# A windowed attention layer with a routed expert layer: shorter warm-up of TensorE, one V chunk in halves, the expert clamp ahead of the heads, and another order of the read-back

## The chip, the cores and the metric

The kernel runs on one core of a Trainium2 chip. The metric is the time of one execution on the device, in microseconds. The engines are called as in the profile: PE is TensorE (PEld its weight loads), ACT is ScalarE, DVE is VectorE, POOL is GpSimd, SP is SyncE, which here issues most of the DMAs.

## The reference

Two sequences of 512 tokens with 512 features are normalised without weights, then go through an attention layer and an expert layer; both results are added to the input.

```python
xn = (x - mean(x)) / sqrt(var(x) + 1e-5)              # (2, 512, 512)
q, k, v = xn @ wq.T, xn @ wk.T, xn @ wv.T             # 32 q heads, 8 kv heads, of 128
s = q @ k.T / sqrt(128), masked to j <= i and i - j < 64
attn = softmax(s) @ v, heads joined, @ wo.T
logits = xn @ W_gate + b_gate                         # 8 experts, the 2 best per token
ffn = mean over the 2 experts e of relu(xn @ W_e[e] + b_e[e])
out = x + attn + ffn
```

## The kernel before, in words

**Precision.** Every matrix operand is held as two halves: a high half, which ACT makes by a cast (`hi`, line 553 of the helper), and a low half, the rest, which POOL (`lo`, L428) or DVE (`w_lo`, L723; `xlo`, L763) makes by a subtraction. A product is three matmuls per 128 rows of the contraction: hi x hi, hi x lo, lo x hi (`product`, L986).

**Front.** The 1024 rows of x are 8 tiles of 128. DVE takes the statistics (`sums`, `variance`, `inverse`) and writes the normalised tile to `ring` (`xn`, L757). PE transposes it (`x_transposed`, L1032), ACT casts the transposed tile to `xT_hi` (`x_hi_half`, L580), DVE subtracts for `xT_lo`. The V weights come in four chunks v0 to v3 into four slots of `stage`; their halves lie in the buffers `w_e` (v0, v1) and `w_o` (v2, v3). ACT casts all four; the low halves of v0 and v2 are POOL's, those of v1 and v3 DVE's. Sixteen value products (`values(n)`) of one tile of x with half of the V weights follow; each is cast by ACT (`v_hi_half`, L571), subtracted by DVE (`v_lo_half`, L717) and written by SP to `v_rows` in DRAM, through four slots `v_new` that are used in turn, so the fifth cast waits for the first write. Between them lie the routing of the tokens and the first k and q products. Ahead of the first transposes PE runs 40 transposes of a constant (`WARM`), and 10 (`WARM // 4`) behind the second tile's transposes.

**Passes.** Eight passes `g`, one per kv head with its four q heads, each of ten steps `s`. Step s computes the scores of unit s (128 queries), the transposes of the softmax of unit s-1, the output product `p_out` of unit s-2 and the heads `p_o` of unit s-1, in that order on PE, with the k and q items of the coming pass between them. In each pass up to three tiles of 128 routed rows go through their expert: POOL gathers them, PE transposes them in steps 1, 3, 5 and multiplies them in steps 2, 4, 7 (`Y_STEP`); DVE adds the bias (L965), ACT clamps (Relu with scale 0.5, L677) into `y`, and POOL adds them by an indirect DMA to `y_rows` in DRAM (L506), for which it waits for the clamp. The clamp waits for the bias add and for the landing of the scatter before it. The heads of the step are cast by ACT (`oT_hi`, L670) and subtracted by DVE (`oT_lo`, L901). The last pass has two expert tiles, in steps 2 and 4.

**End.** SP waits for the last scatter and reads `y_rows` back in eight tiles into `stage` (L384); POOL adds them to `acc` (L535), tiles 6 and 7 first (`SUM_FIRST`), then 0 to 5; DVE adds the output products of the last pass to `acc` (L884), for tiles 6 and 7 behind POOL's sum, for the others ahead of it; SP stores tile after tile from 0 to 7 (L388).

The order on each engine is the order of the program text, written out by hand; every engine runs its own list, and semaphores join them.

Of the kernel before, what the change touches and what calls it, by code (L numbers as in the profile page):

```python
# [53 lines left out]
V_ORDER = [(0, 0), (1, 0), (0, 1), (1, 1)] + [(t, h) for t in range(2, T) for h in range(2)]  # L54
VS = 4
SUM_FIRST = [6, 7]
WARM = 40
FREE = 1


# [4 lines left out]
def tile_at(steps, step, last):  # L65

    c = steps.get(step)
    return None if c is None or (last and c >= ML) else c
# [6 lines left out]

def pre_count(name):

    mine = [c for c in PRE if (c in VEC) == (name in VEC)]
    return mine.index(name) + 1


def pre_arrived(name):

    return 16 * sum(SLOT[c] == SLOT[name] for c in PRE[:PRE.index(name) + 1])
# [11 lines left out]
def build(nc, x, wq, wkv, wo, wg, bg, we, be, out):  # L96
# [14 lines left out]
    with ctx:  # L111
# [154 lines left out]
        def unit(g, u):  # L266
            return FREE + g * T + u
# [7 lines left out]
        def _(sp):  # L275
# [104 lines left out]

            sp.wait_ge(y_added, 16 * (NZ + MT))
            sp.wait_ge(w_split, split_count(G - 1, "e1b", True))
            for t in range(T):
                sp.dma_start(y_in[:, t, :], y_rows[t * P:(t + 1) * P, :]).then_inc(x_in[t], 16)  # L384
            for t in range(T):
                sp.wait_ge(summed, T if t in SUM_FIRST else len(SUM_FIRST) + t + 1)
# [151 lines left out]
        def _(act):  # L538
# [5 lines left out]
            for n in range(2):  # L544
                hi_of[f"q{n}"] = w_q[0][:, 2 * n:2 * n + 2, :, :].rearrange("p a k m -> p (a k m)")
                hi_of[f"o{n}"] = w_o[0][:, 2 * n:2 * n + 2, :].rearrange("p k m -> p (k m)")
                for c in range(MP):
                    hi_of[f"e{c}{'ab'[n]}"] = w_e[0][:, 2 * n:2 * n + 2, :].rearrange("p k m -> p (k m)")

            def hi(name, count):  # L550

                act.wait_ge(w_in[SLOT[name]], count)
                nc.scalar.copy(hi_of[name], staged(name)).then_inc(v_whole if name in VEC else w_hi, 1)  # L553
# [35 lines left out]
            root(0)  # L589
            hi("v0", pre_arrived("v0"))  # L590
            x_hi_half(0)
            hi("v1", pre_arrived("v1"))
            x_hi_half(1)
            hi("v2", pre_arrived("v2"))
            hi("v3", pre_arrived("v3"))
# [37 lines left out]
            def a_pass(g, last):  # L633
                for s in range(STEPS):
                    mine = items_in(s, last)
                    ahead = int(s in OUT_AHEAD)
                    for half, i in mine[:ahead]:
                        item(g, half, i)
                    if 1 <= s <= T:
                        act.wait_ge(pt_mm, unit(g, s))  # L640
                        nc.scalar.copy(pT[0][:, :, :, :].rearrange("p j h q -> p (j h q)"),  # L641
                                       p_pt[:, :]).then_inc(pt_hi, 1)
                    if s in X_EARLY:
                        rows_hi(g, s, last)
                    if s == 0:
                        act.wait_ge(y_mm, tile(g, 0))
                        for name in ("e0a", "e0b"):
                            hi(name, arrived(g, name, last))
                    if s == 1:
                        act.wait_ge(out_mm, unit(g, 0))  # L650
                        for name in ("o0", "o1"):
                            hi(name, arrived(g, name, last))
                    if s < T:

                        act.wait_ge(s_max, unit(g, s + 1))
                        for c in range(4):
                            e = nc.scalar.activation(pr[:, s % 2, c, :], pr[:, s % 2, c, :], ACT.Exp,  # L657
                                                     bias=nmax[:, s % 2, c:c + 1], scale=1.0,
                                                     accum_out=rsum[:, s % 2, c:c + 1])
                        e.then_inc(p_exp, 1)  # L660
                    for half, i in mine[ahead:]:
                        item(g, half, i)
                    if s == 4 and not last:
                        for name in FIRST[1:]:
                            hi(name, arrived(g, name))
                    if s not in X_EARLY:
                        rows_hi(g, s, last)
                    if 1 <= s <= T:
                        act.wait_ge(o_mm, unit(g, s))
                        nc.scalar.copy(oT[0][:, :, :].rearrange("p h (c q) -> p c h q", c=4),  # L670
                                       p_o[:, :].rearrange("p (c h q) -> p c h q", c=4, h=HG)).then_inc(o_hi, 1)
                    if tile_at(Y_STEP, s, last) is not None:

                        c = Y_STEP[s]
                        act.wait_ge(y_bias, tile(g, c) + 1)
                        act.wait_ge(y_added, 16 * NZ + g * (16 * MP) + 16 * c)
                        nc.scalar.activation(y[:, :], p_y[:, :], ACT.Relu, scale=0.5).then_inc(y_relu, 1)  # L677
                    if s in (2, 4) and tile_at(Y_STEP, {2: 4, 4: 7}[s], last) is not None:

                        act.wait_ge(y_mm, tile(g, s // 2))  # L680
                        for name in (f"e{s // 2}a", f"e{s // 2}b"):
                            hi(name, arrived(g, name, last))
                    if s == 3 and not last:
                        act.wait_ge(item_mm, nth(g, 1, 1))
                        hi("k", arrived(g, "k"))
# [6 lines left out]
        def _(dve):  # L692
# [27 lines left out]
            def w_lo(c):  # L720

                dve.wait_ge(v_whole, pre_count(f"v{c}"))
                nc.vector.tensor_tensor(v_slice(w_v[c // 2][1], c), staged(f"v{c}"), F(v_slice(w_v[c // 2][0], c)),  # L723
                                        ALU.subtract).then_inc(v_split, 1)

            def sums(t):

                dve.wait_ge(x_in[t], 16)
                nc.vector.bn_stats(stats[:, t, :], acc[:, t, :]).then_inc(dve_chain, 1)
                chain[0] += 1  # L730
# [29 lines left out]
            def xlo(t):  # L760
                dve.wait_ge(ln_hi, t + 1)
                at = slice(t * P, (t + 1) * P)
                nc.vector.tensor_tensor(xT[1][:, :, at], p_ln[t % 4][:, :].rearrange("p (k c) -> p k c", k=KC),  # L763
                                        F(xT[0])[:, :, at], ALU.subtract).then_inc(ln_lo, 1)
# [5 lines left out]
            xn(0)  # L770
            xn(1)
            xlo(0)
            xlo(1)
            w_lo(1)
            w_lo(3)
            v_lo_half(0)
            sums(2)
# [198 lines left out]
        def _(pe):  # L976
# [12 lines left out]
            def cut(halves, *index):  # L989
                return halves[0][index], halves[1][index]  # L990
# [24 lines left out]
            def values(n):  # L1015

                t, h = V_ORDER[n]
                pe.wait_ge(ln_lo, t + 1)
                if t == 0:
                    pe.wait_ge(w_split, pre_count(f"v{2 * h}"))  # L1020
                    pe.wait_ge(v_split, pre_count(f"v{2 * h + 1}"))
                if n >= 2:
                    pe.wait_ge(v_out, n - 1)
                product(p_item[n % 2][:, :], [(cut(xT, A, k, slice(t * P, (t + 1) * P)), cut(w_v[h], A, k, A))
                                              for k in range(KC)]).then_inc(v_mm, 1)

            def x_transposed(t):
                pe.wait_ge(ln_xn, t + 1)
# [10 lines left out]
                nc.tensor.transpose(p_item[1][:, 0:P], ident[:, :], ident[:, :])  # L1039
            x_transposed(0)  # L1040
            x_transposed(1)
            for _ in range(WARM // 4):
                nc.tensor.transpose(p_item[1][:, 0:P], ident[:, :], ident[:, :])
            values(0)
            values(1)
# [177 lines left out]
```

## Time and profile before

| | us |
|---|---|
| median of three runs (lowest, highest) | 678.6 (677.49, 680.32) |
| the profiled execution, its own time | 675.49 |
| span of the profiled execution, first to last instruction | 673.6 |
| PE busy | 660.4 |
| DVE, ACT, POOL busy | 394.5, 341.6, 304.6 |

The span is the time between the first and the last instruction of the profiled execution; its own time holds a little more on both sides. Busy is the time in which an engine worked, idle time in brackets behind a row of the timeline is what lay before it on its engine, with what ended it. Durations of the rows come from this one execution, so a sum of them is to be held against its time first and against the median after that.

### The profile page before, as it was taken

The page shows a single profiled execution, that of the slowest core. Times are in us where ns is not written, and L with a number is a line of the kernel's source. Part 1 is how long each engine was busy: PE and PEld are TensorE (multiplying, and loading weights), DVE is VectorE, ACT ScalarE, POOL GpSimd, SP SyncE. Part 2 cuts the span into 40 slices and gives each one's busy share as a digit, 9 for nine tenths or more (in the row PEclk, how much of TensorE's full clock was granted, in tenths as well). Part 3 has the DMA queues.
Part 4 walks back from the last instruction along what each step waited for, and adds up shares of the span by engine and source line. Part 5 has one row for each costly group of instructions (what it writes and reads, how often), then busy time and mean ns, then how long its engine had stood idle before and what let it go on. Part 6 is the DMA issues. An engine that isn't in the chain of part 4 may idle for free.

```text
span 673.6 us, 11366 instructions
## 1 busy us (share of the span) xinstructions
PE 660.4 (98%) x3586; PEld 566.6 (84%) x3586; DVE 394.5 (59%) x769; ACT 341.6 (51%) x893; POOL 304.6 (45%) x282
## 2 busy tenths in 40 slices
PE   7999999999999999999999999999999999999995
PEld 6787888888888888888888888888888888888884
DVE  5746267644765367645775366635765376635773
ACT  4332366535663367526664267536664367526551
POOL 5082156522680257423680257424671248324415
PEclk9999999999999999999999999999999999999999
DMA  8776936327360636327360636337360737236144
GB/s 295 262 271 251 252 132 189 90 48 253 93 190 0 170 138 200 77 66 240 105 172 0 179 128 209 67 75 233 109 168 1 201 113 221 48 91 218 33 98 168
DMA packets 64865, 98.56 MB, mean 146 GB/s; under 512 B 5840, under 2 KB 36560, under 8 KB 64848
## 3 DMA queue, kind: packets, MB, share of 16 engines
q1 hardware_dynamic: 59072, 83.92, 39.0%
q0 software_dynamic: 5776, 14.42, 10.3%
q8 instruction: 9, 0.15, 0.1%
q14 instruction: 8, 0.07, 0.0%
HBM read 77.09 MB, written 21.23 MB: 146 GB/s over the span
## 4 chain that ended last, share of the span: by engine, by line
PE 87%; issue 4%; POOL 2%; DMA 2%; DVE 1%; SPq 1%; ACT 1%; POOLq 0%; DVEq 0%; ACTq 0%
PE p_item L986 35%; PE p_out L1168 15%; PE p_y L986 9%; PE p_out L1172 8%; PE p_o L986 6%; PE p_scores L1127 5%; PE p_pt L1140 4%; PE p_scores L1129 2%; PE p_y L1153 1%; POOL acc L535 1%; DMA v_rows<-qT_lo 1%; DMA stage<-in_we 1%; PE p_item L1039 1%; PE p_scores L1061 1%; POOL w_e_lo L428 1%
## 5 line engine op out<-in xcount | busy, mean ns | idle before, releaser
L428 POOL TENSOR_TENSOR w_e_lo<-stage,w_e_hi 128x1024 fp32r<-128x1024 f32 x47 | 120.4, 2766 | 100.2 <-ACT w_e_hi L553 100.2
L657 ACT ACTIVATE ring<-ring,nmax 128x96 f32<-128x96 f32 x256 | 93.0, 369 | 28.1 <-DVE nmax L933 28.1
L986 PE MATMUL p_item<-xT_hi,w_q_hi 128*128 128x512 f32 x256 | 103.5, 404 | 0.0
L1168 PE MATMUL p_out<-w_o_hi,oT_hi 128*128 128x512 f32 x256 | 102.4, 400 | 0.8 <-ACT oT_hi L670 0.8
L1168 PE MATMUL p_out<-w_o_lo,oT_hi 128*128 128x512 f32 x256 | 100.0, 391 | 0.0
L986 PE MATMUL p_item<-xT_lo,w_q_hi 128*128 128x512 f32 x256 | 100.0, 391 | 0.0
L986 PE MATMUL p_item<-xT_hi,w_q_lo 128*128 128x512 f32 x256 | 100.0, 391 | 0.0
L434 POOL TENSOR_TENSOR carry<-iota_e 128x1 f32<-128x1 f32 x69 | 21.3, 309 | 173.9 <-ACT y L677 163.5
L670 ACT CAST oT_hi<-p_o 128x512 fp32r<-128x512 f32 x64 | 37.5, 587 | 115.3 <-PE p_o L986 115.3
L711 DVE TENSOR_TENSOR qT_lo<-p_item,qT_hi 128x512 fp32r<-128x512 f32 x64 | 43.9, 689 | 69.2 <-ACT qT_hi L563 69.1
L884 DVE TENSOR_TENSOR acc<-p_out,acc 128x512 f32<-128x512 f32 x64 | 44.0, 688 | 55.9 <-PE p_out L1172 55.9
L1172 PE MATMUL p_out<-w_o_hi,oT_lo 128*128 128x512 f32 x256 | 68.6, 390 | 0.0
L563 ACT CAST qT_hi<-p_item 128x512 fp32r<-128x512 f32 x64 | 37.0, 581 | 49.9 <-PE p_item L986 49.9
L1127 PE MATMUL p_scores<-kT,qT_hi 128*128 128x192 f32 x256 | 59.2, 302 | 0.0
L641 ACT CAST pT_hi<-p_pt 128x512 fp32r<-128x512 f32 x64 | 37.8, 590 | 41.6 <-PE p_pt L1140 41.6
L901 DVE TENSOR_TENSOR oT_lo<-p_o,oT_hi 128x512 fp32r<-128x512 f32 x64 | 44.0, 688 | 24.3 <-ACT oT_hi L670 24.3
L1129 PE MATMUL p_scores<-kT,qT_lo 128*128 128x96 f32 x256 | 57.7, 231 | 0.0
L986 PEld LDWEIGHTS p_item<-xT_hi,w_q_lo 128*128 128x128 f32 x256 | 48.1, 188 | 10.7
L1172 PEld LDWEIGHTS p_out<-w_o_hi,oT_lo 128*128 128x128 f32 x256 | 48.1, 188 | 10.5
L1168 PEld LDWEIGHTS p_out<-w_o_hi,oT_hi 128*128 128x128 f32 x256 | 48.1, 188 | 10.1 <-DVE acc L884 0.9
L1168 PEld LDWEIGHTS p_out<-w_o_lo,oT_hi 128*128 128x128 f32 x256 | 48.1, 188 | 9.4
L986 PE MATMUL p_o<-pT_hi,v 128*128 128x256 f32 x256 | 56.0, 282 | 0.0
(175 smaller groups left out, 1493.1 us busy)
## 6 DMA issues: line engine op xcount, KB each, us to landing
stage<-in_we SPq DMA_DIRECT2D x46, 512.0 KB, 4.2
stage<-in_wq SPq DMA_DIRECT2D x16, 512.0 KB, 4.4
v<-v_rows SPq DMA_DIRECT2D x32, 256.0 KB, 3.2
stage<-in_wo SPq DMA_DIRECT2D x16, 512.0 KB, 7.4
be_b<-in_be SPq DMA_DIRECT2D x23, 256.0 KB, 3.8
v_rows<-qT_hi SPq DMA_DIRECT2D x16, 256.0 KB, 2.7
v_rows<-qT_lo SPq DMA_DIRECT2D x16, 256.0 KB, 3.5
v<-v_rows SPq DMA_DIRECT2D x32, 128.0 KB, 3.2
```

The costliest lines, as they stand in the source:

```text
L428: nc.gpsimd.tensor_tensor(lo_ap, staged(name), F(hi_ap), ALU.subtract).then_inc(w_split, 1)
L641: nc.scalar.copy(pT[0][:, :, :, :].rearrange("p j h q -> p (j h q)"), p_pt[:, :]).then_inc(pt_hi, 1)
L657: e = nc.scalar.activation(pr[:, s % 2, c, :], pr[:, s % 2, c, :], ACT.Exp, bias=nmax[:, s % 2, c:c + 1], scale=1.0, accum_out=rsum[:, s % ...
L670: nc.scalar.copy(oT[0][:, :, :].rearrange("p h (c q) -> p c h q", c=4), p_o[:, :].rearrange("p (c h q) -> p c h q", c=4, h=HG)).then_inc(o ...
L711: nc.vector.tensor_tensor(qT[1][:, b, :, n, :], src[:, :].rearrange("p (j q) -> p j q", j=NQ), F(qT[0])[:, b, :, n, :], ALU.subtract).then ...
L884: nc.vector.tensor_tensor(acc[:, u, :], p_out[:, :], acc[:, u, :], ALU.add).then_inc(out_acc, 1)
L901: nc.vector.tensor_tensor(oT[1][:, :, :].rearrange("p h (c q) -> p c h q", c=4), p_o[:, :].rearrange("p (c h q) -> p c h q", c=4, h=HG), F ...
L986: ins = nc.tensor.matmul(out_ap, a, b, start=(n == 1), stop=(n == 3 * len(terms)))
L1127: nc.tensor.matmul(p_scores[:, c, :, 0:KW], q_hi, kT_both[:, :, b, keys], start=True, stop=False, skip_group_check=True)
L1129: ins = nc.tensor.matmul(p_scores[:, c, 1, 0:KW], q_lo, kT[0][:, b, keys], start=False, stop=True, skip_group_check=True)
L1168: nc.tensor.matmul(p_out[:, :], oT[0][:, h, :], w_o[n][:, h, :], start=(h + n == 0), stop=False)
L1172: ins = nc.tensor.matmul(p_out[:, :], oT[1][:, h, :], w_o[0][:, h, :], start=False, stop=(h == HG - 1))
```

## The change

It changes four things. PE's first run of constant transposes has 28 of them and the second 20. Chunk v1 is cast by ACT in two operations and its low half is made by DVE in two operations, which stand ahead of `xlo(1)` and no longer behind it; the first value product waits for the first half, and for the second ahead of its third block of the contraction (`k == 2`, the seventh of twelve matmuls). The semaphore `v_whole` counts the two halves, so v3 is its third. ACT's clamp of the expert's rows stands ahead of the cast of the heads in the same step. SP reads `y_rows` back in the order 6, 7, 0 to 5.

```diff
-WARM = 40
+WARM = 28
+WARM_AGAIN = 20
...
 def pre_count(name):
-    mine = [c for c in PRE if (c in VEC) == (name in VEC)]
-    return mine.index(name) + 1
+    if name in VEC:
+        return 2 + VEC.index(name)
+    return [c for c in PRE if c not in VEC].index(name) + 1
...
-            for t in range(T):
+            for t in SUM_FIRST + [t for t in range(T) if t not in SUM_FIRST]:
                 sp.dma_start(y_in[:, t, :], y_rows[t * P:(t + 1) * P, :]).then_inc(x_in[t], 16)
...
+            def v_whole_half(name, n):
+                act.wait_ge(w_in[SLOT[name]], pre_arrived(name))
+                c = int(name[1])
+                nc.scalar.copy(v_slice(w_v[c // 2][0], c)[:, :, 2 * n:2 * n + 2, :],
+                               staged(name)[:, :, 2 * n:2 * n + 2, :]).then_inc(v_whole, 1)
...
             hi("v0", pre_arrived("v0"))
             x_hi_half(0)
-            hi("v1", pre_arrived("v1"))
+            v_whole_half("v1", 0)
+            v_whole_half("v1", 1)
             x_hi_half(1)
...
                         rows_hi(g, s, last)
+                    if tile_at(Y_STEP, s, last) is not None:
+                        c = Y_STEP[s]
+                        act.wait_ge(y_bias, tile(g, c) + 1)
+                        act.wait_ge(y_added, 16 * NZ + g * (16 * MP) + 16 * c)
+                        nc.scalar.activation(y[:, :], p_y[:, :], ACT.Relu, scale=0.5).then_inc(y_relu, 1)
                     if 1 <= s <= T:
                         act.wait_ge(o_mm, unit(g, s))
                         nc.scalar.copy(oT[0][:, :, :].rearrange("p h (c q) -> p c h q", c=4),
                                        p_o[:, :].rearrange("p (c h q) -> p c h q", c=4, h=HG)).then_inc(o_hi, 1)
-                    if tile_at(Y_STEP, s, last) is not None:
-                        c = Y_STEP[s]
-                        act.wait_ge(y_bias, tile(g, c) + 1)
-                        act.wait_ge(y_added, 16 * NZ + g * (16 * MP) + 16 * c)
-                        nc.scalar.activation(y[:, :], p_y[:, :], ACT.Relu, scale=0.5).then_inc(y_relu, 1)
...
+            def w_lo_half(c, n):
+                dve.wait_ge(v_whole, n + 1)
+                at = slice(2 * n, 2 * n + 2)
+                nc.vector.tensor_tensor(v_slice(w_v[c // 2][1], c)[:, :, at, :], staged(f"v{c}")[:, :, at, :],
+                                        F(v_slice(w_v[c // 2][0], c))[:, :, at, :], ALU.subtract).then_inc(v_split, 1)
...
             xlo(0)
+            w_lo_half(1, 0)
+            w_lo_half(1, 1)
             xlo(1)
-            w_lo(1)
             w_lo(3)
...
                 if t == 0:
                     pe.wait_ge(w_split, pre_count(f"v{2 * h}"))
-                    pe.wait_ge(v_split, pre_count(f"v{2 * h + 1}"))
+                    pe.wait_ge(v_split, pre_count(f"v{2 * h + 1}") - (n == 0))
                 if n >= 2:
                     pe.wait_ge(v_out, n - 1)
-                product(p_item[n % 2][:, :], [(cut(xT, A, k, slice(t * P, (t + 1) * P)), cut(w_v[h], A, k, A))
-                                              for k in range(KC)]).then_inc(v_mm, 1)
+                for k in range(KC):
+                    if n == 0 and k == 2:
+                        pe.wait_ge(v_split, pre_count("v1"))
+                    xs, ws = cut(xT, A, k, slice(t * P, (t + 1) * P)), cut(w_v[h], A, k, A)
+                    for i, (a, b) in enumerate(((xs[0], ws[0]), (xs[0], ws[1]), (xs[1], ws[0]))):
+                        ins = nc.tensor.matmul(p_item[n % 2][:, :], a, b, start=(k + i == 0), stop=(k + 1 == KC and i == 2))
+                ins.then_inc(v_mm, 1)
...
             x_transposed(0)
             x_transposed(1)
-            for _ in range(WARM // 4):
+            for _ in range(WARM_AGAIN):
                 nc.tensor.transpose(p_item[1][:, 0:P], ident[:, :], ident[:, :])
             values(0)
```

## Rows read from the trace of the kernel before

**Rows 1.** The page: busy time, share of the span and instructions.

```profile
PE 660.4 (98%) x3586; PEld 566.6 (84%) x3586; DVE 394.5 (59%) x769; ACT 341.6 (51%) x893; POOL 304.6 (45%) x282
```

**Rows 2.** Windows: stretch and length, busy per engine, granted clock, DMA share, GB/s.

```profile
16.00:20.00 4.00, 4.00 (x19) 3.30 (x19) 3.45 (x12) 0.68 (x2) 0.94 (x3) 1.00 0.20 72
20.00:640.00 620.00, 618.68 (x3351) 530.23 (x3350) 363.58 (x710) 321.78 (x840) 284.03 (x253) 1.00 0.49 144
```

**Rows 3.** Timeline of the start: start, length (us), engine, line, operation.

```profile
1.74 6.08 PE L1039 MATMUL p_item<-ident 128*128 128x128 f32 x40 [1.74 <-POOL ident L410]
...
6.40 1.00 DVE L757 TENSOR_SCALAR ring<-acc,mv,rs 128x512 f32<-128x512 f32 x2
...
8.02 2.36 POOL L428 TENSOR_TENSOR w_e_lo<-stage,w_e_hi 128x1024 fp32r<-128x1024 f32 x1 [5.95 <-ACT w_e_hi L553]
...
8.29 0.59 ACT L580 CAST xT_hi<-p_pt 128x512 fp32r<-128x512 f32 x1 [0.35 <-PE p_pt L1032]
...
8.53 1.26 PE L1043 MATMUL p_item<-ident 128*128 128x128 f32 x10
...
10.95 1.22 DVE L723 TENSOR_TENSOR w_e_lo<-stage,w_e_hi 128x1024 fp32r<-128x1024 f32 x1
11.33 3.08 POOL L428 TENSOR_TENSOR w_o_lo<-stage,w_o_hi 128x1024 fp32r<-128x1024 f32 x1 [0.94 <-ACT w_o_hi L553]
...
12.31 0.47 PE L986 MATMUL p_item<-w_e_hi,xT_hi 128*128 128x512 f32 x1 [2.53 <-DVE w_e_lo L723]
...
12.39 3.11 DVE L723 TENSOR_TENSOR w_o_lo<-stage,w_o_hi 128x1024 fp32r<-128x1024 f32 x1 [0.23 <-ACT w_o_hi L553]
```

**Rows 4.** Line 289, loads of v0 to v3, issued at 1.7 to 3.2.

```profile
DMA to landing us min/median/max: 5.2/6.7/8.1
```

**Rows 5.** The chain of work, 20 to 40 us: start, length, what.

```profile
22.82 7.22 DMA v_rows<-qT_lo
...
31.58 5.72 PE p_item L986 x24
```

**Rows 6.** Timeline of step 2 of the first pass.

```profile
101.77 0.69 DVE L965 TENSOR_TENSOR p_y<-p_y,be_b 128x512 f32<-128x512 f32 x1
...
102.43 0.59 ACT L670 CAST oT_hi<-p_o 128x512 fp32r<-128x512 f32 x1 [1.45 <-PE p_o L986]
...
105.92 0.69 DVE L938 TENSOR_TENSOR pT_lo<-p_pt,pT_hi 128x512 fp32r<-128x512 f32 x1 [0.53 <-ACT pT_hi L641]
```

**Rows 7.** Timeline of step 7 of the seventh pass.

```profile
592.26 0.59 ACT L670 CAST oT_hi<-p_o 128x512 fp32r<-128x512 f32 x1 [2.96 <-PE p_o L986]
593.56 0.60 ACT L677 ACTIVATE y<-p_y 128x512 f32<-128x512 f32 x1 [0.72 <-DVE p_y L965]
...
594.32 0.20 POOL L434 TENSOR_TENSOR carry<-iota_e 128x1 f32<-128x1 f32 x1 [15.41 <-ACT y L677]
```

**Rows 8.** Timeline of the last pass and the end.

```profile
642.36 0.69 DVE L965 TENSOR_TENSOR p_y<-p_y,be_b 128x512 f32<-128x512 f32 x1
...
644.94 0.60 ACT L677 ACTIVATE y<-p_y 128x512 f32<-128x512 f32 x1
...
650.84 3.66 SPq L384 DMA_DIRECT2D stage<-y_rows  x8
...
658.25 0.69 DVE L884 TENSOR_TENSOR acc<-p_out,acc 128x512 f32<-128x512 f32 x1 [0.52 <-PE p_out L1172]
659.30 9.97 POOL L535 TENSOR_TENSOR acc<-acc,stage 128x512 f32<-128x512 f32 x8 [11.73 <-DMA stage<-y_rows]
...
667.58 0.69 DVE L884 TENSOR_TENSOR acc<-p_out,acc 128x512 f32<-128x512 f32 x1 [2.45 <-PE p_out L1172]
```

**Rows 9.** Line 384, SP's eight reads of y_rows.

```profile
DMA to landing us min/median/max: 2.7/4.6/5.8
```

**Rows 10.** Line 388, SP's eight stores.

```profile
L388 SPq DMA_DIRECT2D out<-acc x8: 332/335/403, 663.1 to 670.2; - x8
...
DMA to landing us min/median/max: 2.0/2.0/2.5
```

More of the change, by code:

```diff
@@ L667, in a_pass @@
                         rows_hi(g, s, last)
[L668 to L671, printed above, removed]
                     if tile_at(Y_STEP, s, last) is not None:
@@ L677, in a_pass @@
                         nc.scalar.activation(y[:, :], p_y[:, :], ACT.Relu, scale=0.5).then_inc(y_relu, 1)
+                    if 1 <= s <= T:
+                        act.wait_ge(o_mm, unit(g, s))
+                        nc.scalar.copy(oT[0][:, :, :].rearrange("p h (c q) -> p c h q", c=4),
+                                       p_o[:, :].rearrange("p (c h q) -> p c h q", c=4, h=HG)).then_inc(o_hi, 1)
                     if s in (2, 4) and tile_at(Y_STEP, {2: 4, 4: 7}[s], last) is not None:
```

## The prediction

> **What bounds the kernel now.** I read the page first. PE is busy 98% of a span of 673.6 us, every other engine 59% or less [rows 1]. The stages say where the rest lies: from 20 to 640 us PE is busy 618.68 of 620.00 us [rows 2], and when DVE adds PE's last product at 667.58 the span has 6 us to go [rows 8]. So an edit inside the passes is worth nothing unless it makes PE wait; what can be won lies ahead of the first product, in one gap near 31 us, and at the end. The other views are the timelines of those stretches.
>
> At the start the value product of tile 0 waits for DVE's low half of V chunk 1: DVE ends at 12.17, PE starts at 12.31 [rows 3]. Back from there lie PE's transposes of the two tiles of x (the first behind the warm-up, whose 40 end at 1.74 + 6.08 = 7.82, though `ring` tile 0 was ready at about 6.9), ScalarE's cast of x, of chunk v1 and of x again, DVE's `xT_lo` twice, then `w_lo(1)`. At the end POOL adds `y_in` to `acc` eight times from 659.30 to 669.27, and the last store leaves behind it, though DVE's last add of the heads had ended at 668.27 [rows 8].
>
> **Part 1, the warm-up.** The forty transposes take 6.08 us, 0.15 each on the mean, the ten later ones 1.26 us, 0.11 each: the first of the forty ran at the lower level (1.2 GHz), the rest at 2.4 GHz, after the engine had worked without a pause from 1.74 us [rows 3]. Twelve dropped come off the fast end: 12 x 0.11 = 1.3 us, and the warm-up ends at 6.5 in place of 7.8. Then `ring` bounds: two `xn` from 6.40 in 1.00 us, the first ready at 6.92. So x is transposed from 6.95, not from 7.8 (about 0.43 a tile, so the second ends at 7.85). The twenty later transposes cost 2.2 us, to 10.0; ten more than before, 1.1 us, inside a wait that ended at 12.31 and will end near 11.1. Were that cover gone they would cost 1.1 us. A pause of 0.45 us at 6.5 is new; PE paused from 9.8 to 12.3 before and its products then ran at the fast pace of 0.23 us from the second on, so I price the pause at nothing.
>
> **Part 2, the halves of v1.** ScalarE: `w_e_hi` of v0 ends at 7.94 as before, x's cast follows at 7.9 rather than 8.29, where it had waited 0.35 for PE. Chunk v1 lands 5.2 to 6.7 behind its issue at about 2.2; I take 8.5, as v1 was cast at 8.8 without a wait [rows 4]. So the halves run 8.5 to 9.1 and 9.0 to 9.6 (a cast of 512 elements takes 0.59 and the next begins 0.1 before its end; against one cast of chunk v1, 8.8 to 9.8, the split costs about 0.1), x tile 1 ends at 10.05, v2 at 11.0; v3, the last, lands at 3.2 + 8.1 = 11.3 and is cast as before to 12.36.
>
> DVE then has its first half ready at 9.2, but cannot be costed by that. POOL subtracts v0 from 8.02 to 10.38. Three rows show what happens when POOL and DVE both take both operands from `stage` and weights: DVE's `w_lo(3)` begins at 12.39, POOL's v2 ends at 14.41, and the DVE operation ends at 15.50, 1.09 later, which is what a free one takes (1.22); POOL's v2 took 3.08 and not 2.36, and ends at 14.41, 2.24 behind DVE's `w_lo(1)` (12.17) [rows 3]. One stands still while the other works. DVE operations with a PSUM operand (`xT_lo`, 0.69) do not suffer. So the first half runs 10.38 to 10.95, the second to 11.5, x's low half to 12.2. PE's gate is 10.95 plus the 0.14 that it took before: 11.1. The bounds: 10.38 + 0.14 = 10.5 if the halves are not held up (PE also waits for POOL's v0, the gate then), and 12.3 for nothing gained. The second half is wanted six matmuls later, 11.1 + 6 x 0.23 = 12.5, and is there at 11.5.
>
> The Trainium skill (SBUF — State Buffer, section "SBUF: two separate sides") says that VectorE with two SBUF inputs and GpSimd take the shared port pair for a whole instruction, the other blocked. By this rule the first half waits out POOL's subtraction and the front gains 1.2 us; by a port merely shared in bandwidth it would gain up to 1.8. The trace agrees with the rule, by the 3.11 us of `w_lo(3)`.
>
> **What is late next.** POOL's v2, ready at 11.07, waits for the second half (11.5) and ends at 13.75; `w_lo(3)` then ends at 14.85, not 15.50. Product 0 ends near 14.1, its cast at 14.75, its low half starts at 14.85, not near 15.95 (12.31 and the same steps): DVE's whole row behind it (statistics, variance, `xn(2)`, `xn(3)`) is 1.1 us earlier. PE runs products 1 and 2 without a gap. SP sends xn rows, three weight loads and the first values behind `xn(3)`; the DMA queues carry only 72 GB/s from 16 to 20 us, so this backlog starts and lands 1.1 earlier [rows 2]: the `v_rows` write issued at 22.82 landed 7.22 later, at 30.04, and held ScalarE's next cast, DVE's subtraction and with them PE until 31.58, which is most of the 1.32 us that PE stood idle from 20 to 640 us [rows 2, 5]. PE's gap thus ends near 30.5. From there everything up to the end hangs on PE. **Front: 1.1 us**, with 0.5 to 1.8 as bounds.
>
> **Part 3, the clamp ahead of the heads.** Clamp and cast of the heads change places in steps 2, 4 and 7; neither grows. In step 2 the heads are ready at 102.4 and DVE's bias add ends at 102.46: the clamp goes 102.5 to 103.1 and the heads' cast starts 0.53 later. Behind it queue DVE's `oT_lo` and the next softmax; DVE then stood idle 0.53 us before `pT_lo`, which waits for ScalarE, whose next casts stay where they are, so the delay ends there, save 0.2 us in the exponentials [rows 6]. In step 7 the bias add ends at 593.52, the clamp 594.16, the heads 594.63 (before 592.85), `oT_lo` 595.35. ScalarE and DVE had nothing else to do until PE's next q item is out, a product of 12 x 0.23 = 2.7 us begun at 592.1; PE itself wants the heads behind two such items, near 598 [rows 7]. In step 4 the heads come last anyway. The clamp's other wait is for the scatter before it: POOL had issued it before the 15.41 us of idleness that this clamp ended [rows 7] so it has long landed. **Passes: 0.** Uncovered it would cost 8 x 0.53 + 7 x 1.8 = 16.8 us; I take nothing, by rows 6 and 7. In the last step 4 the bias add ends at 643.05, so the last clamp moves from 644.94 to 643.1, the last scatter and the read-back behind it with it, by 1.85: SP's reads begin at 649.0, not 650.84 [rows 8].
>
> **Part 4, the read-back.** SP issues the same eight reads. They landed in 2.7 to 5.8 us [rows 9], the first, on empty queues, I take as the 2.7; the seventh of them (tile 6, issued some 2.8 us behind the first) is what POOL waited for until 659.30. In front, tile 6 lands at 649.0 + 2.7 = 651.7. POOL's eight adds take 1.25 each, so they end near 661.7. Tile 5, the last in order, needs DVE's add of 658.25 to 658.94, and its turn comes at 660.4. Adds of this kind overlapped DVE from 659 to 668 and left its 0.69 unchanged. Now the end is set by DVE: 668.27, store of tile 7 at 668.30. Before, its store was the third of three at once, issued at 670.2 and landed 2.5 later, at 672.65; alone it lands in 2.0, at 670.3 [rows 8, 10]. **Tail: 2.35 us**; 2.0 if it takes 2.3 again. The reads' order alone ends POOL at 663.5, the earlier clamp alone at 667.4: the two parts cover for each other, so they don't add.
>
> **Sum.** 1.1 + 0 + 2.35 = 3.4 us: span 670.2. The profiled execution took 675.49 for its span of 673.6, 1.9 around it; the median of the runs is 678.6, 3.1 above it, and I take the change to pass over to them unchanged: **675.2 us**, 0.5% less.
>
> **Rivals.** (a) *The front's gain is lost on the way*: the write of `v_rows` lands at 30.0 all the same, because the DMA engines are full from 20 to 30 us. For it: a write of 256 KB that takes 7.22 us stands in a long queue. Against: the backlog starts behind `xn(3)`, with queues nearly empty [rows 2, 5]. 678.6 - 2.35 = 676.2. (b) *POOL takes the port between the two halves*: the margin is 0.1 us (10.95 against 11.07). The second half then ends at 13.9, x tile 1 at 14.6, product 1 starts at 15.5, and the front is 0.45 slower: 676.7. (c) *The halves are not held up*: front 1.5 at the gap (`w_lo(3)` still waits for POOL): 674.8. (d) *Only the front counts*: an add on POOL or the store queue still ends last: 677.5. (e) *The other side: the clamp stalls the heads.* One mechanism, in the 15 steps 2 and 7: ScalarE waits for the bias add with the heads ready, its cast of the heads comes 0.53 or 1.8 late, and PE stops before `p_out` or, through DVE, before the transposes of the softmax. It decides from 3.4 / 15 = 0.23 us a step; wholly uncovered it gives 678.6 - 3.4 + 16.8 = 692.0. The idle 0.53 and the 3 us before PE wants the heads speak against it.
>
> A slower level of TensorE after the shorter warm-up would show as products at more than 0.23 us; twelve of them would cost 2.7 us, 677.9, at 3 in 100. The Trainium skill (TensorE: Matmul & The Clock Gate, section "What's actually happening") says that a stretch of idleness sends the engine back to its low level, which speaks against leaving a new pause; the trace had a longer pause, 2.5 us, without that.
>
> **Numbers.** My forecast 0.52, (a) 0.13, (b) 0.09, (c) 0.12, (d) 0.06, (e) 0.05, the clock 0.03. The range 673.5 to 677.5 leaves out (e), the clock and the rims. A measurement of this kernel tells about 0.5% from no change, 3.4 us: my forecast lies just on that bound, so half of it and most of (c) count as faster, 0.42; slower is (e) at 0.05; the rest, 0.53, is within.
>
> **What would show it.** Transposes of x from 6.95; DVE's first half ending near 10.95, the first product at 11.1 and no gap in it; the gap ending at 30.5 rather than 31.58; DVE's last add 1.1 earlier in the span; POOL's adds starting near 650.6 in the new span, ended by 661, no pause of PE in the passes beyond those of now. Wrong would be: a stop inside product 0, a pause before `p_out` or `p_pt`, or a store of tile 5 behind tile 7's add.

## The result and the profile after

The changed kernel takes **672.4 us** (median of 17 runs, 670.36 to 674.93); the kernel before took 678.09 in as many runs beside it (674.05 to 680.46). The ratio is 0.993 with a 95% interval of 0.9914 to 0.9947: 4.75 us less, 3.6 to 5.8. The medians themselves lie 5.7 us apart. So the change makes the kernel faster, by about 0.7%, and the time is 2.8 us under the predicted 675.2, outside the range; 0.5 us of that is the kernel before, whose median came out at 678.09 and not 678.6. In what follows a saving in us is worked out from the ratio, where nothing else is said.

The page of the profiled execution (673.32 us, span 671.6, granted clock 1.000) and two stretches by windows, columns as in [rows 1, 2]:

```profile
PE 660.2 (98%) x3584; PEld 566.1 (84%) x3584; DVE 396.6 (59%) x770; ACT 342.5 (51%) x894; POOL 304.2 (45%) x282
```

```profile
20.00:640.00 620.00, 618.24 (x3349) 529.95 (x3348) 364.67 (x709) 322.68 (x840) 283.83 (x253) 1.00 0.49 144
16.00:20.00 4.00, 4.00 (x20) 3.30 (x19) 3.46 (x11) 1.10 (x3) 1.68 (x7) 1.00 0.35 123
```

Between 20 and 640 us nothing has moved (PE 618.24 us busy, 618.68 before). The start by its timeline, beside [rows 3]:

```profile
1.74 4.62 PE L1062 MATMUL p_item<-ident 128*128 128x128 f32 x28 [1.74 <-POOL ident L412]
6.98 0.66 PE L1055 MATMUL p_pt<-ident,ring 128*128 128x128 f32 x4 [0.62 <-DVE ring L774]
7.93 2.35 PE L1066 MATMUL p_item<-ident 128*128 128x128 f32 x20
8.61 1.05 ACT L562 CAST w_e_hi<-stage 128x1024 fp32r<-128x1024 f32 x1 [3.13 <-DMA stage<-in_wkv]
9.74 2.36 POOL L430 TENSOR_TENSOR w_e_lo<-stage,w_e_hi 128x1024 fp32r<-128x1024 f32 x1 [7.67 <-ACT w_e_hi L562]
10.78 2.47 DVE L740 TENSOR_TENSOR w_e_lo<-stage,w_e_hi 128x512 fp32r<-128x512 f32 x2
12.68 2.83 POOL L430 TENSOR_TENSOR w_o_lo<-stage,w_o_hi 128x1024 fp32r<-128x1024 f32 x1 [0.59 <-ACT w_o_hi L562]
12.79 0.47 PE L1047 MATMUL p_item<-w_e_hi,xT_hi 128*128 128x512 f32 x1 [2.52 <-DVE w_e_lo L740]
```

ScalarE waited for chunk v0 until 8.61 (6.89 before): in this execution v0 landed 1.7 us later, and that delays everything behind it. So the first product starts at 12.79, later than the 12.31 of before, though only 4.18 behind v0's cast and not 5.42. Nor is PE's pause ahead of it shorter, 2.52 against 2.54.

The end, by its timeline, and the last store with its time to landing (2.0 us), beside [rows 8, 10]:

```profile
644.53 0.19 POOL L436 TENSOR_TENSOR carry<-iota_e 128x1 f32<-128x1 f32 x1 [7.31 <-ACT y L683]
649.87 4.36 SPq L386 DMA_DIRECT2D stage<-y_rows  x8
652.71 2.54 POOL L537 TENSOR_TENSOR acc<-acc,stage 128x512 f32<-128x512 f32 x2 [6.23 <-DMA stage<-y_rows]
655.47 7.52 POOL L537 TENSOR_TENSOR acc<-acc,stage 128x512 f32<-128x512 f32 x6 [0.21 <-DMA stage<-y_rows]
668.39 0.69 DVE L902 TENSOR_TENSOR acc<-p_out,acc 128x512 f32<-128x512 f32 x1 [2.44 <-PE p_out L1195]
```

```profile
L390 SPq DMA_DIRECT2D out<-acc x1: 332/332/332, 669.2 to 669.2; - x1
DMA to landing us min/median/max: 2.0/2.0/2.0
```

POOL is done at 662.99, and DVE's last add sets the end. From the start of that add to the end of the span it is 671.6 - 668.39 = 3.2 us; before, 673.6 - 667.58 = 6.0. From first product to last add it is 655.60 us, and 655.27 before. Between these two executions, then, the span's 2.0 us is the tail's 2.8 less 0.5 at the start and 0.3 between. The runs gained 4.75 us by the ratio and 5.7 by the medians. The rest is not in the two profiles: it has to lie in how often something happens, and the experiments had to find it.

### The profile page after: what moved, and what is told of

The parts are those of the page before. It is cut to its first block, busy times and chain, and to the rows that moved or that the text cites. A ratio compares the mean times of both kernels' runs of the same rounds, so it can differ in the third digit from the quotient of the medians.

```text
span 671.6 us, 11364 instructions
## 1 busy us (share of the span) xinstructions
PE 660.2 (98%) x3584; PEld 566.1 (84%) x3584; DVE 396.6 (59%) x770; ACT 342.5 (51%) x894; POOL 304.2 (45%) x282
## 3 DMA queue, kind: packets, MB, share of 16 engines
q0 software_dynamic: 5776, 14.42, 10.4%
## 4 chain that ended last, share of the span: by engine, by line
PE 94%; DVE 2%; DMA 2%; SPq 0%; ACT 0%; issue 0%; DVEq 0%; ACTq 0%
PE p_item L1004 33%; PE p_out L1191 17%; PE p_y L1004 10%; PE p_out L1195 9%; PE p_o L1004 7%; PE p_scores L1150 5%; PE p_pt L1163 4%; PE p_item L1047 4%; PE p_scores L1152 3%; PE p_y L1176 1%; DMA v_rows<-qT_lo 1%; DMA stage<-in_wkv 1%; PE p_scores L1084 1%; DVE w_o_lo L733 0%; DVE w_e_lo L740 0%; PE p_y L1095 0%
```

## The experiments

The kernel before ran with each group again: medians 677.96 (26 runs), 677.93 (25), 678.47 (20) and 678.31 (17). Each kernel's ratio is against that of its group.

**First group: the parts.** The whole once more:

> The whole change again, beside its parts. Theory A (the prediction: front 1.1, tail 2.35): 3.4 us less than before in the medians, first product near 11.1 in a profile in which chunk v0 lands near 6.9. Theory B (the timed runs gain more because the front is worth over 2 us in them): 4.5 to 5 us less. A profile in which v0 lands late (8.6) begins its first product near 12.8 by both.

672.75 us (6 runs), 0.9916 (0.9892 to 0.9939). First product at 12.46, v0's cast at 8.26: 4.20 apart.

The front alone, both its parts:

```
-WARM = 40                        +WARM = 28
-    for _ in range(WARM // 4):   +    for _ in range(20):
+    v_whole_half, w_lo_half and the product cut at k == 2, as in the change
```

> Only the warm-up counts and the halves of v1 (the end and the passes as before). Theory A: 1.1 us less than before. Theory B: 2 to 3 us less. Theory C (the gain beyond the prediction sits at the end): 1.1 or less.

676.19 (12), 0.9973 (0.9954 to 0.9992): 1.8 us. In its trace PE's granted clock is 0.50 from 13 to 16 us, behind a pause of 2.01 us:

```profile
12.00:13.00 1.00, 0.78 (x3) 0.72 (x4) 1.00 (x3) 0.97 (x2) 0.89 (x1) 0.91 1.06 406
13.00:14.00 1.00, 1.00 (x4) 0.71 (x4) 1.00 (x2) 0.11 (x1) 1.00 (x1) 0.50 1.05 389
```

The read order alone:

```
-for t in range(T):
+for t in SUM_FIRST + [t for t in range(T) if t not in SUM_FIRST]:
     sp.dma_start(y_in[:, t, :], ...)
```

> Only the read-back with tiles 6 and 7 in front. Theory A: 2.35 us less than before; POOL's adds start some 5.6 us earlier than before and end near 663.5, the store of tile 7 stands alone behind DVE's last add. Theory C: 3.5 or more.

675.56 (12), 0.9962 (0.9943 to 0.9982): 2.6 us.

The clamp alone:

```
+clamp of the expert's rows (y_bias, y_added, activation)
 cast of the heads
-clamp of the expert's rows
```

> Only the clamp ahead of the heads. Theory A: POOL's adds shift by 1.85, end near 667.4, so 2.0 us less than before, nearly as much as the reordered reads give; nothing in the passes. Rival (e): PE pauses in steps 3 and 8 and the time rises.

675.69 (9), 0.9964 (0.9948 to 0.9981): 2.4 us. Last add to span's end: 3.17 us with the reads' order alone, 3.23 with the clamp alone. Each suffices; the two do not add. The trace of the clamp alone also has a pause inside the passes: ScalarE waited 2.47 us for a load of expert weights, and its exponentials, and so PE's transposes, came late. It isn't the clamp that does this, for g_warm60 below, whose clamp stands behind the heads as before, has the same pause with 0.95 us.

```profile
617.92 1.05 ACT L553 CAST w_e_hi<-stage 128x1024 fp32r<-128x1024 f32 x1 [2.47 <-DMA stage<-in_we]
621.34 0.66 PE L1140 MATMUL p_pt<-ident,ring 128*128 128x128 f32 x4 [1.42 <-DVE ring L955]
```

**Second group: the parts of each part.** The warm-up alone (28 and 20), the halves alone (40 and 10 kept), and read order with clamp:

> Only the warm-up counts, 28 and 20. Theory D (formed from the profiles so far: in the kernel before, the first product starts 4.49 us behind the end of the 40 warm-up transposes, which take 6.1 to 7.1 us as the rise to the fast pace comes earlier or later): the warm-up no longer gates, so most of the front's gain is here, 0.5 to 1.5 us in the medians, and in the profile the first product starts some 0.3 us earlier than in the profile of before, or 1 us earlier than with a warm-up of 7.1. Theory A: 0.3 us, as chunk v1's cast and subtraction stand on the path.

> Only the halves of v1. Theory D: the warm-up of 40 still gates, first product 4.49 - 0.6 behind its end, 0.4 to 0.8 us less than before. Theory A: 0.8.

> Read-back order and clamp together, the front as before. Theory D: each takes POOL off the end by itself, so together 2.85 us less than before and no more than the reordered reads alone (2.4 to 2.9). Rival: the parts add, 4 us or more.

676.05 (12), 0.9978 (0.9956 to 1.0); 675.63 (12), 0.9968 (0.9951 to 0.9984); 675.05 (9), 0.9951 (0.9935 to 0.9967). Together the tail's two parts give 3.3 us (2.2 to 4.4), while the tail itself is 2.9 us shorter in the trace (3.12 against 6.02). The warm-up alone brings 1.5 (0 to 3.0), though the first product of its trace (12.28) starts as in that of before (12.31). That raised a suspicion that something besides the start of the product pays; it is no proof, as the interval reaches 0 and the trace of before is a fast one.

With the whole change, DVE subtracts v0 too, ahead of `xT_lo`, so that POOL has nothing there that could hold the halves up (the waits for v0 go over to DVE's semaphore with it):

```
-VEC = ["v1", "v3"]                       +VEC = ["v0", "v1", "v3"]
-for name in ("v0", "v2"): lo(name, ...)  +lo("v2", pre_count("v2"))     # POOL
+w_lo(0)
 xlo(0)
 w_lo_half(1, 0)
```

> The whole change, but DVE subtracts chunk v0 too (ahead of xT_lo of tile 0), so that its halves of v1 do not wait for POOL's subtraction of v0. By the exclusion of POOL and DVE the first product should start about 3.5 us behind the cast of v0 (1.05 + 1.1 + 0.7 + 0.56 + 0.14) in place of 4.2, so 0.5 to 1 us less than the whole change if the write of v_rows comes as much earlier. If POOL and DVE merely share, DVE has 1.1 us more to do and nothing is won.

671.72 (6), 0.9909 (0.9887 to 0.9931). DVE's two halves take 1.28 us and not 2.47, and the product starts 3.65 us behind v0's cast (7.41 to 11.06), not 4.2:

```profile
7.41 1.05 ACT L561 CAST w_e_hi<-stage 128x1024 fp32r<-128x1024 f32 x1 [1.86 <-DMA stage<-in_wkv]
8.49 1.23 DVE L732 TENSOR_TENSOR w_e_lo<-stage,w_e_hi 128x1024 fp32r<-128x1024 f32 x1 [1.04 <-ACT w_e_hi L561]
10.23 1.28 DVE L739 TENSOR_TENSOR w_e_lo<-stage,w_e_hi 128x512 fp32r<-128x512 f32 x2
11.06 0.47 PE L1048 MATMUL p_item<-w_e_hi,xT_hi 128*128 128x512 f32 x1 [0.55 <-DVE w_e_lo L739]
```

**What the traces gave: two rules and a suspect.** The counts take in the traces of the later groups. (1) Over eight executions with the old front the first product starts at the later of v0's cast + 4.97 and the warm-up's end + 4.49; over seven with the halves, and v0 left to POOL, at v0's cast + 4.19. v0's cast began between 6.75 and 9.03 in all the traces, and forty transposes took 6.0 to 7.3 us, whatever the kernel. (2) The time between the first product and DVE's last add is 654.3 to 656.0 us in the traces without a slow product, 655.3 in that of before. (3) In some traces the granted clock falls to 0.50 in the first product, and in others of the same kernel it doesn't. Each timed run lists its mean granted clock, and there such a fall shows: 0.997 and less, against 0.999 and 1.000. Two limits of this count: it doesn't say where in the run the clock fell, and in kernels with the long tail the clock falls at the end too, while PE is idle. The trace of f_halves reads 0.997 on the mean with a clock of 1.00 all the way to 669 us, the two traces of a long tail with a fall at the start (f_front, g_warm60) read 0.996. So for kernels with the long tail 0.997 decides nothing, and only 0.996 and less is counted here.

**Third group: the pause and the start.** The kernel before with 60 transposes and again 10, which makes the start late:

```
-WARM = 40   +WARM = 60    (10 later ones kept)
```

> The kernel before with a first warm-up of 60 transposes in place of 40 (cost doubled on purpose, nothing else). Theory D (warm-up gates the first product whenever its end + 4.49 lies behind the cast of v0 + 4.97): first product near the warm-up's end + 4.49, 14.5 to 15.6 us, and 1.5 to 2.2 us more than before in the medians. Theory F (the front does not reach the end, it is taken up by the write of v_rows): first product as late, but under 0.7 us more in total.

679.29 (12), 1.0009 (0.9993 to 1.0025). The first product starts at 14.42, by rule (1) some 1.4 us later than behind a warm-up that ends at 8.5, and the kernel loses 0.6 us by the ratio, -0.5 to 1.7. That is Theory F's number, and the interval takes in the low end of Theory D's, so the two are not told apart; a delay at the start is not worth more than its length. Its clock falls less often (0.996 and less in 3 of 12 runs, against 12 of 20 of the kernel before beside it), which may hide part of the delay. Why it does is open, for PE's pause in its trace is 2.53 us as before.

The whole change, with 10 later transposes in place of 20, and with 4 at first and 10 later:

```
g_again10:  WARM = 28, WARM_AGAIN = 10        g_cold:  WARM = 4, WARM_AGAIN = 10
```

> The whole change with 28 and 10 transposes in place of 28 and 20. By the prediction the ten more lie inside a wait, so the same time as the whole change (4 to 5.5 us less than before), with the products at 0.23 us from the second on. If the clock falls in the longer pause, matmuls of the first product take 0.45 us.

> The whole change with 4 and 10 warm-up transposes. If the warm-up does what it seems to, x is transposed and the first products run at the low level: matmuls 0.43 to 0.45 us apart in part of product 0, 1.5 to 4 us more than the whole change. If the level rises by itself ahead of the first product, no difference.

The first: 675.33 (10), 0.9953 (0.9935 to 0.9971): those ten transposes are worth 2.6 to 2.9 us by the medians against the whole change (672.4, 672.75), 1.6 to 2.5 by the ratios. Seven of its ten runs show the fall (median 676.07; the other three 673.46). Its profiled execution (682.32 us, by far its slowest) has the longest pause of all ahead of the product, PE idle for 3.98 us behind a late v0, and the clock falls before the product begins:

```profile
7.96 1.25 PE L1066 MATMUL p_item<-ident 128*128 128x128 f32 x10
13.20 0.77 PE L1047 MATMUL p_item<-w_e_hi,xT_hi 128*128 128x512 f32 x1 [3.98 <-DVE w_e_lo L740]
```

```profile
10.00:12.00 2.00, 0.00 (x0) 0.00 (x0) 1.41 (x2) 2.00 (x6) 1.84 (x1) 0.82 1.05 409
12.00:13.00 1.00, 0.00 (x0) 0.00 (x0) 1.00 (x2) 1.00 (x2) 0.51 (x1) 0.50 1.05 402
16.00:18.00 2.00, 2.00 (x6) 1.57 (x5) 0.97 (x1) 0.00 (x0) 1.59 (x7) 0.50 0.84 303
```

It has a second fall, and this one lies in the passes. ScalarE waited 3.74 us for a load of expert weights (cast at 621.58), PE stood idle for 1.75 us, and behind that its 128x512 matmuls start 0.43 apart until 629:

```profile
625.00 0.66 PE L1163 MATMUL p_pt<-ident,ring 128*128 128x128 f32 x4 [1.75 <-DVE ring L973]
```

```profile
625.00:630.00 5.00, 5.00 (x19) 4.21 (x20) 3.91 (x7) 4.22 (x12) 2.06 (x2) 0.66 0.34 121
```

So a low mean clock can also come from a late load in the passes, which no warm-up reaches.

The second: 674.01 (6), 0.9938 (0.9914 to 0.9962), no worse than the first with 24 transposes fewer. It starts at the low pace and has not left it when the product begins (the product's matmuls start 0.43 apart until 15.4 us), but its pause is only 0.56 us and its product starts at 11.81, 4.19 behind v0's cast; one run of six shows a fall. Its median is 1.3 us under that of the first, which is within the noise of 6 and 10 runs; that a slow first product costs less than a fall is not shown.

The version with v0 on DVE, and besides it the second half of step 0's expert weights cast behind the exponentials:

```
 if s == 0: hi("e0a", ...)
-           hi("e0b", ...)
 exponentials
+if s == 0: hi("e0b", ...)
```

> As the kernel in which DVE subtracts v0 too, and besides ScalarE casts the second half of the step's first expert behind the exponentials of step 0, not ahead of them (in one trace a late landing of these weights held the exponentials and PE for 1.4 us, in another for 0.2). First product 3.65 behind the cast of v0. 0.2 to 0.5 us less than that kernel if such late landings come in every third run; the same if they are rare.

673.19 (6), 0.9927 (0.9905 to 0.995). No gain over f_v0dve (671.72), and three of six runs with a fall (median 674.52, against 672.08 in the other three). The cause of those falls is open: its own trace has none. A pause in the passes like that of g_again10 is one candidate.

**Fourth group: the pause by itself.** The kernel with only the two parts of the tail, run as it is (f_tail again) and with 22 later transposes in place of 10, and so 12 more in the wait ahead of the first product:

```
h_tail10:  for _ in range(10)          h_tail22:  for _ in range(22)
```

> The same with 10 (the end of the changed kernel, the front of the kernel before), once more, beside it: mean clock 0.997 or less in most runs, 2.5 to 3.3 us less than before.

> The end of the changed kernel with the front of the kernel before, but 22 transposes behind those of x in place of 10 (40 ahead as before). Nothing on the path is moved earlier. Theory G (PE's pause ahead of the first product lets its clock fall to 1.2 GHz in most executions, and filling that pause is worth some 2 us where it would have fallen): mean clock 0.999 or more in most runs, 1 to 1.6 us less than the same kernel with 10. Theory D alone (only the start of the first product counts): no difference.

675.31 (12), 0.9956 (0.9939 to 0.9973), against 673.5 (6), 0.9936 (0.9916 to 0.9956): **1.8 us** by the medians and 1.4 by the ratios, from twelve transposes that compute nothing. Nine of twelve runs show the fall (median 675.38, the other three 672.87); of the six with 22, none. The traces are well matched at the start: the first products begin at 13.07 and 13.05. With 10, by timeline and by windows:

```profile
9.28 1.25 PE L1043 MATMUL p_item<-ident 128*128 128x128 f32 x10
13.07 0.61 PE L986 MATMUL p_item<-w_e_hi,xT_hi 128*128 128x512 f32 x1 [2.53 <-DVE w_e_lo L723]
13.47 0.63 PE L986 MATMUL p_item<-w_e_lo,xT_hi 128*128 128x512 f32 x1
```

```profile
13.00:14.00 1.00, 0.93 (x3) 0.77 (x4) 0.99 (x1) 0.00 (x0) 1.00 (x1) 0.62 1.06 396
14.00:15.00 1.00, 1.00 (x4) 0.80 (x3) 1.00 (x1) 0.00 (x0) 1.00 (x1) 0.50 1.12 340
16.00:18.00 2.00, 2.00 (x9) 1.62 (x8) 0.23 (x1) 0.32 (x1) 1.46 (x5) 0.83 0.39 151
```

With 22:

```profile
9.26 2.56 PE L1044 MATMUL p_item<-ident 128*128 128x128 f32 x22
13.05 0.47 PE L987 MATMUL p_item<-w_e_hi,xT_hi 128*128 128x512 f32 x1 [1.22 <-DVE w_e_lo L724]
13.36 0.40 PE L987 MATMUL p_item<-w_e_lo,xT_hi 128*128 128x512 f32 x1
```

```profile
13.00:14.00 1.00, 0.95 (x4) 0.85 (x5) 1.00 (x1) 0.00 (x0) 1.00 (x1) 1.00 1.05 384
14.00:15.00 1.00, 1.00 (x6) 0.79 (x6) 1.00 (x1) 0.00 (x0) 1.00 (x1) 1.00 1.13 374
```

Behind a pause of 2.53 us the matmuls start 0.43 apart, at 1.2 GHz; behind one of 1.22 they start 0.23 apart, at 2.4 GHz. The first product's twelve take 4.59 us in the one chain and 3.00 in the other. From the first product to the last add it is 657.28 us against 655.23, so 2.05. Of this 1.59 is the slower product; the rest is mostly the write of `v_rows`, which took 7.96 us here and 7.33 there. In the traces of f_read and f_front, which show the fall too, the same stretch is 656.26 and 656.38 us, only 0.2 to 2.1 above the traces at full clock (654.3 to 656.0): PE's wait for that write, 1.65 us in h_tail10, is 0.54 and 0.76 there. So what a fall costs at the end depends on that wait.

The whole change with 30 later transposes, and v0 on DVE with 26:

```
h_full30:  WARM = 28, WARM_AGAIN = 30     h_v0dve26:  f_v0dve with WARM_AGAIN = 26
```

> The whole change with 28 and 30 transposes: they end near 11.1, ahead of the first product at 12 to 12.8. Theory G: no run with the fall, 0.2 to 0.4 us less than the whole change on average, whose first product stays 4.19 behind the cast of v0.

> DVE subtracts v0 too, warm-up 28 and 26. First product 3.65 behind the cast of v0 (11 to 11.8), warm-up ended at 10.7. No fall of the clock; 0.5 to 1 us less than the whole change, 6 us less than before.

672.84 (6), 0.9931 (0.9912 to 0.9951), and **671.57** (6), 0.9911 (0.9891 to 0.9931). Neither has a fall in six runs. The first equals the whole change (672.4, 672.75): ten transposes more bring nothing measurable. The second is the best of all, below both kernels of the case: 6.0 us under the one before by the ratio, 1.3 under h_full30 beside it, though not measurably under f_v0dve (671.72). Its first product starts 4.13 us behind v0's cast (6.75), not 3.65 as expected, and PE goes over to it from the transposes without a pause:

```profile
8.12 3.00 PE L1067 MATMUL p_item<-ident 128*128 128x128 f32 x26
10.88 0.48 PE L1048 MATMUL p_item<-w_e_hi,xT_hi 128*128 128x512 f32 x1
```

Here the 26 transposes themselves held the product, by about 0.5 us (an estimate from 4.13 - 3.65).

## Why the prediction fell short

**Part 1, the warm-up: right in its steps.** It ended at 6.36 (6.5 was said), and x was transposed from 6.98 (6.95).

**Part 4 and the end of part 3, the tail: right.** Predicted 2.35 us. In five traces without the tail's parts it is 5.4 to 6.0 us from DVE's last add to the end, 5.7 on the mean; in thirteen with one or both of them 3.1 to 3.3. So 2.5 on the mean, and 2.8 between the two profiled executions. That the parts cover for each other was right too (3.17 and 3.23 alone, 3.12 together), and rival (d) is out.

**Part 2, the halves: right as a mechanism, its gain subject to chance.** The halves waited out POOL's subtraction as predicted: DVE ends them together at 13.25 in 2.47 us for what takes 1.28 undisturbed, and the product follows v0's cast by 4.2, where 11.1 - 6.89 = 4.2 was said. The sentence on the port pair (the Trainium skill, SBUF — State Buffer, section "SBUF: two separate sides") is borne out: 4.19 with POOL at work, 3.65 without. Rival (c) fell by that, and rival (b) as well: POOL's v2 began behind the first half, at 12.68, yet no product stopped. But 1.1 us was worked out from one execution, whose v0 and whose warm-up were both early. By rule (1) the median v0 cast of all the traces (about 7.7) and a warm-up of 6.8 us would start the old first product at about 13.0 and the new at 11.9. So the gain is 0.8 us (4.97 - 4.19) where v0 was the bound, and about 1.1 where the warm-up's end was.

**Passes: right at 0.** PE 618.24 against 618.68 us; from the first product to the last add 654.3 to 656.0 in ten traces at full clock, with clamp or without, 655.27 before. No trace has a stall that the clamp's new place explains, so rival (e) is out: the pauses of PE in the passes (1.42 us in f_clamp, 0.95 in g_warm60, 0.61 in h_full30, three in g_again10) all come before transposes of the softmax, behind a load of expert weights that ScalarE had waited 2.1 to 3.7 us for. In step 7 the clamp starts at 594.34, behind DVE's bias add, and the cast of the heads follows at 594.83, over two us before PE wants it. Rival (a) is out as it was put: behind h_v0dve26's first product at 10.88 the write of `v_rows` was issued at 21.40 and landed at 28.56, so that chain does follow the front. But a part of the gain may be lost on the way. Among the traces without a fall and without a slow product, the first product is 654.3 to 655.4 us ahead of the last add in the four with the old front (655.05 on the mean) and 654.9 to 656.0 in the seven with the halves (655.66).

**The clock: the step that failed.** It is the sentence "PE paused from 9.8 to 12.3 before and its products then ran at the fast pace of 0.23 us from the second on, so I price the pause at nothing", and with it that "ten more than before, 1.1 us, inside a wait" were only a cost that the wait hides. A pause of 2.5 us is not free: the profiled execution was one of the minority that got away with it. Where the tail is short the falls can be counted by the mean clock: 32 of 42 runs with the old front show one (f_read 10 of 12, f_clamp 8 of 9, f_tail 5 of 9, h_tail10 9 of 12), and 3 of 23 of the changed kernel. With the long tail the count is blurred: of the 88 runs of the kernel before in the four groups 56 show 0.996 or less, 25 show 0.997 and 7 more than that; of the 36 of f_front, f_warm and f_halves 9 show 0.996 or less and 7 show 0.997. In most kernels the runs with a fall are about 2 us slower than the others: 674.87 against 672.29 inside the changed kernel, 675.48 against 673.86 in f_tail, 675.38 against 672.87 in h_tail10. (In f_clamp the one run without a fall, 676.23, is slower than the median of the others, 675.57, and a late v0 lengthens both the pause and the time, so this is not a price of the fall alone.) The ten transposes more fill 1.1 us of the pause, the halves end it 0.8 us sooner behind v0, and most falls are gone. That is worth 1.3 to 1.8 us, an estimate: 0.76 - 0.13 of the runs at 2 us each is 1.3, and the clean pair, 10 against 22, says 1.8 by its medians.

Put together: tail 2.5, first product 0.8 to 1.1, clock 1.3 to 1.8, sum 4.6 to 5.4, where 4.75 was measured by the ratio and 5.7 by the medians. The prediction had the first two, as 3.4, and priced the third at nothing. The split is less sure than the sum: the kernels that have the tail alone gained 3.0 and 3.3 us in the runs (h_tail10, f_tail), and f_front, the front alone, 1.8 (0.5 to 3.1), where the terms say 2.5 and 2.1 to 2.9; the intervals allow either. The prediction had the third term in hand. The Trainium skill (TensorE: Matmul & The Clock Gate, section "What's actually happening"), cited there against the new pause, says that idleness sends the engine back to its low level. The runs mostly agree: nine of twelve runs of h_tail10, with a pause of 2.53 us in its trace, show a fall, and none of the six of h_tail22, with 1.22. I had turned it on the pause that the change makes and not on the one that it shortens, and let one execution overrule it.

The sentence on the median fell with it. "The median of the runs is 678.6, 3.1 above it, and I take the change to pass over to them unchanged" took the profiled execution for a typical one with a constant beside it; it was 3.1 us faster than typical, by the lucky v0, the short warm-up and a clock that held. An excess of the runs over their own profile can be a stall that the profile doesn't show, and a change may remove it. (One slip in the numbers: half of the forecast's 0.52 and most of the 0.12 of (c) make at most 0.38, not 0.42.)

Still open: why the fall comes in some runs and not in others of the same kernel (the changed one's profile has a pause of 2.52 us and none), how the gain divides between the terms, and what made g_best, whose profile shows a pause of 1.20 us and no fall, fall in three of six.

## What to carry to other kernels

Put the profiled execution's time beside the runs before summing: where it is faster than their median by more than the gain in question, look for what it escaped, and compare the granted clock of each run, not only of the profile. Where PE waits a few microseconds behind a warm-up, fill most of the wait; transposes that compute nothing cost nothing there, as long as they end ahead of the data, and a dozen were worth 1.8 us. A warm-up too long for the data it waits for bounds the start itself, and work that only moves out of the last reduction is worth its length once, however many edits do it.

## What the runs showed of the hardware

- The granted clock fell from 1.00 to 0.50 in or just behind pauses of PE of 1.75 us (g_again10, in the passes), 2.01 (f_front), 2.53 (f_read, f_clamp, h_tail10, g_warm60) and 3.98 (g_again10, already in the pause). It did not fall behind pauses of 2.53 (before), 2.52 (after), 2.10 (f_full) and 3.22 (f_tail, the same kernel as h_tail10). When it falls at the start, it stays there to 16.2 to 18.4 us, while PE is busy without a pause. At 0.50 the 128x512 matmuls start 0.43 us apart, at 1.00 0.23.
- The granted clock doesn't tell the pace alone: with four transposes at first (g_cold) it reads 1.00 from 12 to 15 us, yet the matmuls start 0.43 apart:

```profile
12.38 0.63 PE L1047 MATMUL p_item<-w_e_lo,xT_hi 128*128 128x512 f32 x1
12.80 0.63 PE L1047 MATMUL p_item<-w_e_hi,xT_lo 128*128 128x512 f32 x1
```

- The same forty transposes took 6.0 to 7.3 us from one execution to another, and the first V chunk was cast between 6.75 and 9.03: over 2 us of scatter ahead of the first product, of which a single profile shows one draw.
- The run's time outside the span is 1.74 to 1.78 us in kernels with the halves and 1.88 to 1.92 in those without; some 0.15 us of the gain lies there, unexplained.
- A load of expert weights that ScalarE had to wait 2.1 us or more for stopped PE for 0.61 to 1.75 us in four of the 18 traces (f_clamp, g_warm60, h_full30, g_again10), whatever the edit.
